# State-space stage: pairs of states in drive, scan and product by C, with more tiles in PSUM and one bank for z

### What does this kernel compute?

```python
# x: 16 batches of 64 tokens, D=512, D_INNER=1024, D_STATE=16
xz = x @ W_in;  x_e, z = split(xz)
xc = silu(causal depthwise conv(x_e, conv_w) + conv_b)
x_dbl = xc @ W_x                      # delta_r (64), B (16), C (16)
delta = softplus(delta_r @ W_dt + b_dt)
deltaA = exp(delta[..., None] * A)    # A = -exp(A_log), one value per channel and state
deltaB_x = delta[..., None] * B * xc[..., None]
H[t] = deltaA[t] * H[t-1] + deltaB_x[t]           # for each channel and each of 16 states
y = einsum('bldn,bln->bld', H, C) + xc * D
out = (y * silu(z)) @ W_out
```

### What does the change do?

- Drive, scan and product by C each work on two states in one instruction: [128, 2, 256] in place of [128, 256]. The drive reads dx with a broadcast over the two states. The scan runs over both states as one row of 512; the first column of every batch has dA = 0, as before.
- Buffers: 2 pairs (4 states) each for dA, drive, state and product. The drive of pair m+1 is issued ahead of the scan of pair m and waits for the scan of pair m-1, which is the instruction before it on DVE unless something else stands there. Before, it waited for a scan two steps back.
- dx is made before the last scan of a channel tile, and the next tile's first drive after it.
- `log_rest` and the gated sum `y_sum` move from SBUF to PSUM. z has one bank in place of two, its matmuls come one slot later, its tanh and gate one slot earlier than before (12 and 13, with the matmuls ending in slot 8).
- ACT still makes one state per instruction, PE still adds one state per matmul.

```diff
-            NA = 3
-            dA = sb("dA", [P, NA, QT])
-            hs = sb("state", [P, 4, QT])
-            hc = sb("state_C", [P, 4, QT])
+            NR = 2
+            dA, hs, hc = (sb(n, [P, NR, 2, QT]) for n in ("dA_pair", "state_pair", "state_C_pair"))
-            bank_z = [ps(f"bank_z{i}", [P, D]) for i in range(2)]
+            bank_x, bank_d, bank_z = (ps("bank_" + n, [P, D]) for n in ("x", "dt", "z"))
-            NX = 3
-            bank_dx = [ps(f"bank_dx{i}", [P, 2, QT]) for i in range(2)]
-            dx, bx = bank_dx[0][:, 0, :], [bank_dx[(i + 1) // 2][:, (i + 1) % 2, :] for i in range(NX)]
+            bank_bx = [ps(f"bank_bx{i}", [P, 2, QT]) for i in range(NR)]
+            bank_dx = ps("bank_dx", [P, 2, QT])
+            dx, spc = bank_dx[:, 0, :], bank_dx[:, 1, :]
...
-            UNIT, XMM, ZMM, PAD, TAP, ADD = 8, (0, 1, 2, 3), (4, 5, 6, 7), 8, (9, 10, 11, 13), (11, 12, 14)
-            TANH_Z, GATE_Z, TANH_X, GATE_X = 13, 14, 17, 19
+            UNIT, XMM, ZMM, PAD, TAP, ADD = 8, (0, 1, 2, 3), (5, 6, 7, 8), 8, (9, 10, 11, 13), (11, 12, 14)
+            TANH_Z, GATE_Z, TANH_X, GATE_X = 12, 13, 17, 19
...
# POOL, step(q, j, n), i = pair number
-                        pl.wait_ge(sc, NA + i + 1)
-                        pl.wait_ge(y_mm, i + 1)
-                        pl.tensor_tensor(hc[:, n % 4, :], hs[:, n % 4, :], BC[:, q % 2, 1, n, :],
-                                         ALU.mult).then_inc(hc_ok, 1)
+                        if n % 2:
+                            pl.wait_ge(sc, NR + i + 1)
+                            pl.wait_ge(y_mm, i + 1)
+                            pl.tensor_tensor(hc[:, i % NR, :, :], hs[:, i % NR, :, :], BC[:, q % 2, 1, n - 1:n + 1, :],
+                                             ALU.mult).then_inc(hc_ok, 1)
...
# DVE
-                        last["bx"][n] = c.count(dve.tensor_tensor(bx[i % NX], dx,
-                                                                  BC[:, q % 2, 0, n, :], ALU.mult))
+                        if i >= NR:
+                            dve.wait_ge(sc, NR + i - NR + 1)
+                        last["bx"][m] = c.count(dve.tensor_tensor(
+                            bank_bx[i % NR][:, :, :], dx.unsqueeze(1).to_broadcast([P, 2, QT]),
+                            BC[:, q % 2, 0, 2 * m:2 * m + 2, :], ALU.mult))
...
-                                gsum[:, :], xc[:, q % 2, j, :], chan[:, j, CD:CD + 1], bankY[j % 2][:, 0:QT],
+                                bankY[j % 2][:, 0:QT], xc[:, q % 2, j, :], chan[:, j, CD:CD + 1], bankY[j % 2][:, 0:QT],
...
                     def step(q, j, n):
+                        if J > 0 and n in (4, 6):
+                            gate_y(*prev, (n - 4) // 2)
+                        if n == N - 2 and nxt[0] < NQ:
+                            prepare(*nxt)
+                        if n % 2 == 0:
+                            need["next"] = last["bx"][m]
+                            if n < N - 2:
+                                drive(q, j, m + 1)
+                            return
+                        dve.wait_ge(chain, need["next"])
+                        dve.wait_ge(da_ok, 2 * i + 2)
+                        dve.wait_ge(hc_ok, i + 1)
...
+                        dve.tensor_tensor_scan(hs_p, dA_p, bx_p, 0.0, ALU.mult, ALU.add).then_inc(sc, 1)
+                        if n == N - 1 and nxt[0] < NQ:
+                            drive(*nxt, 0)
```

More of the change, by code:

```diff
@@ L743, in build @@
             th = sb("tanh", [P, 2, QT])
-            gsum = sb("y_sum", [P, QT])
-            spc = sb("log_rest", [P, QT])
-            NA = 3
-            dA = sb("dA", [P, NA, QT])
-            hs = sb("state", [P, 4, QT])
-            hc = sb("state_C", [P, 4, QT])
+            NR = 2
+            dA, hs, hc = (sb(n, [P, NR, 2, QT]) for n in ("dA_pair", "state_pair", "state_C_pair"))
             bc_d = nc.dram_tensor("bc_scratch", (NQ, 2 * N, QT), F32).ap()
-            bank_x, bank_d = (ps("bank_" + n, [P, D]) for n in ("x", "dt"))
-            bank_z = [ps(f"bank_z{i}", [P, D]) for i in range(2)]
+            bank_x, bank_d, bank_z = (ps("bank_" + n, [P, D]) for n in ("x", "dt", "z"))
             bankY = [ps(f"bankY{i}", [P, D]) for i in range(2)]
-            NX = 3
-            bank_dx = [ps(f"bank_dx{i}", [P, 2, QT]) for i in range(2)]
-            dx, bx = bank_dx[0][:, 0, :], [bank_dx[(i + 1) // 2][:, (i + 1) % 2, :] for i in range(NX)]
+            bank_bx = [ps(f"bank_bx{i}", [P, 2, QT]) for i in range(NR)]
+            bank_dx = ps("bank_dx", [P, 2, QT])
+            dx, spc = bank_dx[:, 0, :], bank_dx[:, 1, :]
             p_in, wx_in, wdt_in, wo_in = sem("params_in"), sem("wx_in"), sem("wdt_in"), sem("wout_in")
@@ L856, in _ @@
                     pl.dma_start(Wout[:, :, :], a["L0_attn_W_out"].rearrange("(j p) n -> p j n", p=P)).then_inc(wo_in, 16)
-                    pl.sem_inc(hc_ok, 4)
+                    pl.sem_inc(hc_ok, NR)
                     pl.sem_inc(added, 2 * TAPS)
@@ L873, in step @@
                     def step(q, j, n):
-                        i = (q * JD + j) * N + n
+                        i = ((q * JD + j) * N + n) // 2
                         if j == 0 and n == 0:
@@ L886, in _ @@
                 def _(pe):
-                    for s, v in ((z_mm, 2), (y_mm, 4)):
+                    for s, v in ((z_mm, 2), (y_mm, NR)):
                         pe.sem_inc(s, v)
@@ L896, in project @@
                         elif k == 0:
-                            pe.wait_ge(zg, U + 1)
-                        mm = pe.matmul(cols((bank_x, bank_z[w])[z]), Win[:, w, z, k, :],
+                            pe.wait_ge(zg, 2 + U)
+                        mm = pe.matmul(cols((bank_x, bank_z)[z]), Win[:, w, z, k, :],
                                        xnT[:, k, q * QT:(q + 1) * QT], start=(k == 0), stop=(k == KD - 1))
@@ L930, in slot, with last_out @@
                                       start=True, stop=True).then_inc(d_mm, 1)
-                    def last_out(j, banks=(bank_x, bank_z[0])):
+                    def last_out(j, banks=(bank_x, bank_z)):
                         pe.wait_ge(yo, 2 + JD * (NQ - 1) + j + 1)
@@ L959, in step @@
                             pe.wait_ge(yo, J + 1)
-                        pe.wait_ge(hc_ok, 4 + J * N + n + 1)
-                        pe.matmul(bankY[j % 2][:, 0:QT], ident[:, :], hc[:, n % 4, :],
-                                  start=(n == 0), stop=(n == N - 1)).then_inc(y_mm, 1)
+                        i = (J * N + n) // 2
+                        if n % 2 == 0:
+                            pe.wait_ge(hc_ok, NR + i + 1)
+                        mm = pe.matmul(bankY[j % 2][:, 0:QT], ident[:, :], hc[:, i % NR, n % 2, :],
+                                       start=(n == 0), stop=(n == N - 1))
+                        if n % 2:
+                            mm.then_inc(y_mm, 1)
                         if q > 0 and N * j + n in OUT:
@@ L1004, in tanh_z @@
                         act.wait_ge(zg, 2 + U)
-                        act.activation(th[:, 1, :], cols(bank_z[u % 2]), ACT.Tanh, scale=0.5).then_inc(z_th, 1)
+                        act.activation(th[:, 1, :], cols(bank_z), ACT.Tanh, scale=0.5).then_inc(z_th, 1)
                     def tanh_x(q, u, k):
@@ L1045, in step @@
                             act.wait_ge(neg_ok, 2)
-                        act.wait_ge(sc, i + 1)
-                        act.activation(batches(dA[:, i % NA, :])[:, :, 1:S], batches(delta[:, q % 2, j, :])[:, :, 1:S],
+                        if n % 2 == 0:
+                            act.wait_ge(sc, i // 2 + 1)
+                        act.activation(batches(dA[:, i // 2 % NR, n % 2, :])[:, :, 1:S], batches(delta[:, q % 2, j, :])[:, :, 1:S],
                                        ACT.Exp, scale=chan[:, j, n:n + 1]).then_inc(da_ok, 1)
@@ L1054, in _ @@
                 def _(dve):
-                    for s, v in ((xs, 2), (zg, 2), (part_ok, 1), (sc, NA), (yo, 2)):
+                    for s, v in ((xs, 2), (zg, 2), (part_ok, 1), (sc, NR), (yo, 2)):
                         dve.sem_inc(s, v)
                     c = Chain(dve, chain)
-                    for n in range(NA):
-                        c.count(dve.memset(batches(dA[:, n, :])[:, :, 0:1], 0.0))
+                    for n in range(2 * NR):
+                        c.count(dve.memset(batches(dA[:, n // 2, n % 2, :])[:, :, 0:1], 0.0))
                     dve.wait_ge(neg_ok, 1)
@@ L1064, in _ @@
                     dve.tensor_scalar(chan[:, :, 0:N], chan[:, :, 0:N], -1.0, None, ALU.mult).then_inc(neg_ok, 1)
-                    last = {"bx": {}}
+                    last, need = {"bx": {}}, {}
                     def gate_x(q, u, part):
@@ L1073, in gate_z @@
                         dve.wait_ge(z_th, JD * q + u + 1)
-                        dve.scalar_tensor_tensor(yz[:, q % NY, u, :], th[:, 1, :], 1.0, cols(bank_z[u % 2]),
+                        dve.scalar_tensor_tensor(yz[:, q % NY, u, :], th[:, 1, :], 1.0, cols(bank_z),
```

(46 more changed lines are left out.)

### What did one profiled run look like?

The page is one execution under the profiler, slowest core; times in us unless marked ns, Lnnn a source line. Parts: engine busy times, 40 slices in busy tenths (PEclk is TensorE's granted clock), DMA queues, the critical chain, the costliest instruction groups (busy, mean ns, idle before and its releaser), DMA issues. The chain is left out here.

```text
span 1897.5 us, 26951 instructions
## 1 busy us (share of the span) xinstructions
PE 1666.2 (88%) x7634; PEld 1262.3 (67%) x7634; DVE 1381.6 (73%) x2423; ACT 1081.8 (57%) x1945; POOL 547.3 (29%) x705
## 2 busy tenths in 40 slices
PE   6899999999999995788799789778762999999996
PEld 4488888888888873455366366334352788888884
DVE  4255555555565552399999999999953899999995
ACT  3644444444444433666666566555522788888884
POOL 0200000000000002278688678777713011111011
PEclk9999999999999997889899989989965999999998
DMA  5000001000011004410311301200065076455112
GB/s 205 28 28 29 29 28 55 28 28 28 28 57 60 1 1 104 149 53 23 112 34 34 112 24 44 90 0 1 1 232 186 15 240 220 159 161 166 25 30 61
DMA packets 87568, 138.01 MB, mean 73 GB/s; under 512 B 11040, under 2 KB 43952, under 8 KB 87456
## 3 DMA queue, kind: packets, MB, share of 16 engines
q1 hardware_dynamic: 81840, 123.73, 19.2%
q0 software_dynamic: 5648, 13.37, 3.3%
HBM read 225.22 MB, written 20.92 MB: 130 GB/s over the span
## 5 line engine op out<-in xcount | busy, mean ns | idle before, releaser
L880 POOL TENSOR_TENSOR state_C<-state,BC_rows 128x256 f32<-128x256 f32 x512 | 391.4, 765 | 162.2 <-DVE state L1162 152.7
L961 PE MATMUL bankY<-state_C,ident 128*128 128x256 f32 x1024 | 353.9, 442 | 93.3 <-POOL state_C L880 91.0
L1162 DVE TENSOR_TENSOR_SCAN state<-dA,bank_dx 128x256 f32<-128x256 f32 x512 | 346.5, 677 | 11.2 <-DVE bank_dx L1120 6.3
L961 PEld LDWEIGHTS bankY<-state_C,ident 128*128 128x128 f32 x1024 | 179.2, 204 | 246.9 <-POOL state_C L880 212.2
L1048 ACT ACTIVATE dA<-delta,channel_params 128x252 f32<-128x252 f32 x512 | 248.7, 502 | 130.8 <-DVE state L1162 128.5
L645 DVE TENSOR_REDUCE neg_max<-bankS 128x1 f32<-128x512 f32 x128 | 88.4, 691 | 216.9 <-PE bankS L510 211.5
L1120 DVE TENSOR_TENSOR bank_dx<-bank_dx,BC_rows 128x256 f32<-128x256 f32 x512 | 212.0, 414 | 1.1
L247 PE MATMUL bankJ<-Wv_HL,ctxT_HL 128*128 128x512 f32 x768 | 193.8, 403 | 1.5 <-DVE ctxT_HL L260 1.5
L247 PE MATMUL bankJ<-ctxT_HL,Wk_HL 128*128 128x512 f32 x768 | 192.3, 399 | 0.0
L853 POOL DMA_DIRECT2D channel_params<-in_L_attn_A_log x1 | 0.9, 918 | 642.4 <-POOLq L127 642.4
L247 PEld LDWEIGHTS bankJ<-Wv_HL,ctxT_HL 128*128 128x128 f32 x768 | 143.7, 192 | 31.7 <-issue 1.9
(11 more groups left out here) (215 smaller groups left out, 2722.4 us busy)
## 6 DMA issues: line engine op xcount, KB each, us to landing
Ve<-in_L_ffn_V SPq DMA_DIRECT2D x25, 2048.0 KB
We<-in_L_ffn_W SPq DMA_DIRECT2D x25, 2048.0 KB
Woe<-in_L_ffn_W_out SPq DMA_DIRECT2D x25, 2048.0 KB
ctx_rows<-in_ctx SPq DMA_DIRECT2D x16, 1024.0 KB, 5.5
Win<-in_L_attn_W_in SPq DMA_DIRECT2D x64, 256.0 KB, 3.0
BC_rows<-bc_scratch SPq DMA_DIRECT2D x16, 1024.0 KB, 10.7
slot_rows_scratch<-zeros SPq DMA_DIRECT2D x23, 258.0 KB, 6.3
slot_rows<-slot_rows_scratch SPq DMA_DIRECT2D x23, 256.0 KB, 2.7
```

The costliest lines, as they stand in the source:

```text
L880: pl.tensor_tensor(hc[:, n % 4, :], hs[:, n % 4, :], BC[:, q % 2, 1, n, :], ALU.mult).then_inc(hc_ok, 1)
L961: pe.matmul(bankY[j % 2][:, 0:QT], ident[:, :], hc[:, n % 4, :], start=(n == 0), stop=(n == N - 1)).then_inc(y_mm, 1)
L1162: dve.tensor_tensor_scan(hs[:, n % 4, :], dA[:, i % NA, :], bx[i % NX], 0.0, ALU.mult, ALU.add).then_inc(sc, 1)
```

### How long did it take before?

| | |
|---|---|
| time, median of 3 (lowest to highest) | 1901.65 us (1901.64 to 1902.29) |
| the profiled execution's own time | 1899.3 us |
| its span | 1897.5 us |
| granted TensorE clock, mean of the span | 0.94 |
| the state-space stage in the span | about 740 to 1400 us |
| PE busy in the span | 1666.2 us (88%) |
| DVE busy in the span | 1381.6 us (73%) |
| ACT busy in the span | 1081.8 us (57%) |
| POOL busy in the span | 547.3 us (29%) |

### What was predicted before the run?

The prediction took DVE to bound the stage: about 9 us from pairs, 4 from dx, 6 from the second gate and a little from log rest, together about 20, less a few, leaving 16: 1885.5 us, range 1868 to 1904 us.

### What happened to the run time?

The edit cost 2.9% of the run time.

The changed kernel takes 1959.40 us (median of 4, 1956.60 to 1963.09), the kernel before 1901.64 us in the same comparison. The ratio is 1.0294, with a 95% interval from 1.0279 to 1.0309. The kernel before was measured again beside the experiments, at 1903.50 us for the first four and 1903.74 us for the last two (both medians of 13), so a difference between runs of different comparisons is good to about 2 us.

What follows compares the result with a forecast made beforehand.

Steps and rivals of the forecast that it cites:

- DVE bounds the stage: Whole stage: DVE sets the pace; two states take 1.82 us in the last quarter, and POOL waits mostly for the scan.
- A pair takes about 0.10 us less, and 0.13 us more where the drive needs the scan just before it: DVE's drives and scans: four pairs a channel tile gain 0.10 us, four lose 0.03 us, about 9 us over 32 tiles.
- the prediction's terms: DVE, each channel tile: four pairs gain 0.10 us, four lose 0.03 us; dx off its drive's front saves 0.13 us.
- The second gate of y falls to 0.40 us: DVE's second gate of the gated sum, now read from PSUM: from 0.59 to 0.40 us, saving 6 us.
- A little comes from log rest: DVE's work on log rest, moved to PSUM: a small saving, given no number.
- the whole gain forecast for DVE: DVE's savings from pairs, dx, second gate of y and log rest: together about 20 us.
- Only a few of the 20 us go where slots are woven in: Woven slots: PE 92% and POOL 83% busy, coupled more coarsely by two pairs of buffers; 16 us of gain left.
- The strongest way to the other side: POOL over twice 0.77 us a pair, or PE stalls: 0.15 us a pair more, about 1912 us; slower had chance 0.15.
- The 16 us that the prediction gave: Whole kernel: the gain left of about 20 us after a few go in the woven slots, giving 1885.5 us.
- the rival: Dt matmul stretch: low clock, 0.50 against 0.97, is the loss; with earlier matmuls time stays above 1945 us; no chance given.

### Why was the prediction wrong?

The main cause of the 57.8 us is the distance between PE's dt matmul (the projection that gives delta) and ACT's reading of it. It was three slots in both kernels. A slot is one state; in the changed kernel a scan, a product and a sum are due only every second slot, and PE comes to its dt matmul only after a product of two states (1.29 us in place of 0.77 us). So ACT, which stands in front of the dA of a coming scan, waited 78.8 us in all in place of 39.2 us, and DVE stood 54.9 us ahead of its scans in place of 11.2 us. With the dt matmuls alone issued three slots earlier, and every second one in the idle bank of z, the changed kernel took 1920.98 us in place of 1959.40 us. With them one slot later and nothing else, the kernel before took 1939.17 us in place of 1903.74 us. Both ways the same lever moves 35 to 38 us. Most of the rest is the gate of xc, which now runs into POOL's product (6.8 us once the dt matmuls come earlier), and the z matmuls, which end four slots ahead of ACT's tanh of z where they ended six ahead before (14.1 us for packing them into two slots on top of that, 6.8 us of it ahead of the first scan).

Point by point:

- *DVE bounds the stage.* True where steps stand alone (the last quarter). In the other quarters DVE was nearly full before (97.68 us of the 100 from 960 to 1060 us), but the ring over POOL, PE and ACT had almost no slack in slots 86 to 110, and one slot was enough to make it the bound.
- *A pair takes about 0.10 us less, and 0.13 us more where the drive needs the scan just before it.* Right. In the last quarter of after, such a pair takes 1.85 us (1.72 + 0.13), against 1.82 us for two states before:

```profile
1357.94 0.70 DVE L1122 TENSOR_TENSOR bank_bx<-bank_dx,BC_rows 128x512 f32<-128x512 f32 x1
...
1358.55 1.21 DVE L1168 TENSOR_TENSOR_SCAN state_pair<-dA_pair,bank_bx 128x512 f32<-128x512 f32 x1
...
1359.79 0.70 DVE L1122 TENSOR_TENSOR bank_bx<-bank_dx,BC_rows 128x512 f32<-128x512 f32 x1
...
1360.40 1.21 DVE L1168 TENSOR_TENSOR_SCAN state_pair<-dA_pair,bank_bx 128x512 f32<-128x512 f32 x1
1361.52 0.41 DVE L1112 TENSOR_TENSOR bank_dx<-delta,xc 128x256 f32<-128x256 f32 x1
```

  A channel tile there went from 15.73 to 15.30 us; the prediction's terms give 0.41 us (four pairs at 0.10, four at -0.03, 0.13 for dx), 0.43 us were measured. Over the whole last quarter only 0.9 us were left to the end of the last scan: DVE waited 2.1 us for PE's last sums ahead of three gates of y, none before. Behind that scan, the last gate of y then waited 4.0 us for them in place of 2.2 us.
- *The second gate of y falls to 0.40 us.* Right: 591 to 398 ns, 6.2 us in all. But the gate of xc, not looked at, rose from 396 to 985 ns in the 24 places among the steps (14.1 us), since its odd slot now puts it behind a drive, in the middle of POOL's product. With that gate one slot later these took 526 ns, and 6.8 us came back once the dt matmuls stood earlier.
- *A little comes from log rest.* The sign was wrong: with its output in PSUM the first of the three instructions rose from 277 to 414 ns (4.4 us over 32), and the other two kept their 0.41 us. dx, now made before the last scan of a tile, came into POOL's product in 7 of 32 places and took 1.05 to 1.40 us there: 19.6 us in all in place of 15.9 us. Adding the logarithm to delta, 1.20 us before, took 1.79 us in three places (1.7 us more). With the gate of xc that is 23.9 us, more than the whole gain forecast for DVE, and its busy time in the span didn't fall at all (1381.6 and 1383.0 us).
- *Only a few of the 20 us go where slots are woven in, since PE and POOL had some room (92% and 83% busy).* This is the step that failed. The three woven quarters took 51.7 us more, with every engine less busy than before, and the first scan came 6.7 us later, for which the prediction had no term. The room was read from busy shares; what counted was the order of waits from scan to product, sum, dt matmul, ACT's reading, dA and back to a scan, against the time between the slots.
- *The strongest way to the other side: POOL over twice its time, or PE with one z bank, about 1912 us.* POOL took 1288 ns for a pair, under twice 765. One z bank alone, with its new slots, made the kernel before about 5 us faster (1898.21 against 1903.50 us; ratio 0.9973, 0.9961 to 0.9986). Only together with the pairs did its waits cost: with dt and the xc gate mended, packing the z matmuls into two slots took 1914.15 to 1900.03 us. No run gave the changed kernel two banks again, so what the bank itself costs, apart from the slots, is open. The place was right in part, the size (0.15 us a pair) far too small.

The three steps add up: 38.4 us (dt), 6.8 us (xc gate), 14.1 us (z), 59.4 us in all, and leave a kernel of 1900.03 us, 0.2% under the 1903.74 us of before. The 16 us that the prediction gave were thus not there even with these three mended. The trace of that kernel shows where they are: against the kernel before, DVE spends 12.2 us more in four groups (3.1 on the gate of xc, 3.1 on dx, 4.3 on the first step of log rest, 1.7 on the sum for delta) and stands 9.7 us longer ahead of its scans (20.9 against 11.2 us). This is read from the groups; no run took it away.

The low clock was the rival. In the changed kernel it was 0.50 in the costliest stretch of the dt matmuls, where the kernel before had 0.97, and a dt matmul took 1.22 us in place of 0.70. But the first stall of quarter 1, 1.74 us, came at a clock of 1.00, and with the dt matmuls earlier the same stretch took 21.0 us at 0.59 and at 0.74. So the low clock began as a consequence and alone is not enough for the loss. In the second stall it did lengthen the dt matmul that ACT waited for; its own share of the 38 us was not isolated. Nor was it tried whether more buffers than two pairs would have given the ring its slack back.

### What carries over to other kernels?

Where other work is woven into a software pipeline at fixed slots, a lead of so many slots is time, and joining two steps into one instruction spends it: list for each woven item which engine must have done what, how many slots ahead, and whether the reader stands in front of something on the critical path. Busy shares don't show this; follow one woven item through all engines in the timeline and take the smallest slack. After a change of the issue order, look also at what now runs beside a shared neighbour, as the xc gate did.

### What did the runs show of the hardware?

- The scan costs 1.7 times as much per column as a product: 256 more columns took 0.52 us more from the scan's start to the next instruction that doesn't need it (1.12 against 0.60 us), 2.0 ns a column, and 0.30 us more in the drive (0.61 against 0.31 us), 1.2 ns a column. The Trainium skill (DVE: opcode table, instruction layouts, handler registers and perf-mode slots, section "Datapath and trigger behaviour") says that the scan runs at half throughput; the trace comes near it with 1.7 times.
- A DVE instruction of 256 columns with both inputs in SBUF that came into the middle of a POOL instruction ended 0.21 to 0.33 us behind POOL's, however much of POOL's was left; one of 1024 columns ended 1.08 us behind it (1.20 us where POOL was idle). All 24 gates of xc among the steps of the changed kernel did so (0.98 us long, into a product of 1.27 us; 0.40 us where POOL was idle), and so did 21 of the 24 with the gate one slot later (0.54 us, into the last part of POOL's sum for the convolution). None of the 256 drives, which have one input in PSUM, took over 0.70 us. Some with two inputs in SBUF that started within 0.16 us of POOL's own start ran at once, in 0.43 us. The Trainium skill (GPSIMD Engine Reference, section "Specifications") says that POOL shares its SBUF interfaces with DVE instructions that have two SBUF inputs; the runs agree, and so does the second gate of y, which fell from 591 to 398 ns when one of its two inputs moved to PSUM: before, 13 of the 32 had come into POOL's product and taken 0.85 to 0.94 us.
- TensorE's clock went from 1.00 to 0.50 in this stage after PE had stood idle for 2.56 us. The rule in the Trainium skill (TensorE: Matmul & The Clock Gate, section "What's actually happening") that too little recent activity brings 1.2 GHz agrees with the fall.
